# First attention on float16 pairs in 32-row tiles of TensorE, with unread full-array products at set places

### What is the reference?

```python
def reference(x, ...):
    x = x + 0.5 * _L0_ffn_ref(_layernorm(x), ...)     # spline-weight gated FFN
    x = x + _L0_attn_ref(_layernorm(x), ...)          # the attention of this change
    x = x + 0.5 * _L0_ffn_ref(_layernorm(x), ...)
    x = x + 0.5 * _L1_ffn_ref(_layernorm(x), ...)     # ternary-weight gated FFN
    x = x + _L1_attn_ref(_layernorm(x), ...)          # 16 heads of 128, 4 key groups
    x = x + 0.5 * _L1_ffn_ref(_layernorm(x), ...)
    return x

def _L0_attn_ref(hidden_states, Wq, Wk, Wv, Wo, learnable_bias, softmax_offset):
    # B=1, S=1024, Dm=256, H=32 heads of D=8, float32
    q = (hidden_states @ Wq.T).reshape(B, S, H, D)    # k, v in the same way
    q = _apply_rope(q, cos, sin)
    k = _apply_rope(k, cos, sin)
    scores = jnp.einsum('bhid,bhjd->bhij', q, k) * scale
    bias = jnp.where(in_band, learnable_bias[:, jnp.clip(diag, 0, MAX_BIAS_LENGTH - 1)], 0.0)
    scores = scores + bias[None]                      # band: 0 <= i - j < 128
    scores = jnp.where(causal[None, None], scores, -jnp.inf)
    m = jnp.maximum(jnp.max(scores, axis=-1), off)
    p = jnp.exp(scores - m[..., None])
    denom = jnp.sum(p, axis=-1) + jnp.exp(off - m)
    out = jnp.einsum('bhij,bhjd->bhid', p, v) / denom[..., None]
    return out.transpose(0, 2, 1, 3).reshape(B, S, Dm) @ Wo.T
```

### What was edited?

Each head has 32 rows of its own in one tile: 24 rows of part products (three of the products of two float16 parts of query and key), two rows for the maximum, in float16. All eight groups' queries and keys stay in memory. The first look contracts 24 rows and the second 26, with head h in the array's rows 32h to 32h+31, and the order of the first look alternates between two heads. The scores of two heads go into one pair of banks, and one exponential reads both. The maximum is split into two parts. Long unread products (`keep_clock`) are issued ahead of the scores of units 0, 4 and 5 of a group, in the numbers of `FILL`, and three after each pair of the first units. The value products stay as they were.

```diff
-TWO_ONES = struct.unpack("f", struct.pack("I", 0x3F803F80))[0]
+TWO_ONES = struct.unpack("f", struct.pack("I", 0x3C003C00))[0]
...
-QK_ROWS = 72
+QK_ROWS = 3 * D0
...
-        MT3 = z("MT3", [3 * GH, 2, S], BF16)
+        MTR = z("MTR", [2 * GH, 2, HALF], F16)
+        z.at = zone_z + 4096
         oS = z("oS", [P, S], F32)
         zone_kt = z.at
-        KT3 = z("KT3", [P, 3, GH, S], BF16)
-        QT0 = z("QT0", [P, GH, S], BF16)
+        K4 = z("K4", [P, NG, S], F16)
+        Q4 = z("Q4", [P, NG, S], F16)
...
-        M3 = z("M3", [P, TB, GH, 3], BF16)
-        mt = [z(f"mt{i}", [P, TB, GH], F32) for i in range(3)]
+        M2 = z("M2", [P, TB, GH, 2], F16)
+        mt = [z(f"mt{i}", [P, TB, GH], F32) for i in range(2)]
...
-        parts = z("parts", [P, 4, 3, 2, HALF], BF16)
+        parts = z("parts", [P, 4, 2, 2, HALF], F16)
...
+        qk_dram = nc.dram_tensor("qk_dram", (2, 3, D0, H0, S), F16, kind="Internal").ap()
+
+
+        PART_OF_ROW = ((0, 1, 0), (0, 0, 1))
+        SCORE_ROWS = QK_ROWS + 2
+
+        def head_rows(tile, g, h, rows, lo, n):
+            return tile[32 * h:32 * h + rows, g, lo:lo + n]
...
-        LOOK1 += [(g, h, k) for g in range(1, NG) for lo, hi in ((0, 4), (4, N1)) for h in range(GH) for k in range(lo, hi)]
+        LOOK_ORDER = ((0, 3, 1, 2), tuple(range(4, N1)))
+        LOOK1 += [(g, h, k) for g in range(1, NG) for order in LOOK_ORDER
+                  for h0 in range(0, GH, 2) for k in order for h in (h0, h0 + 1)]
+
+        def half_ends(g):
+            return (LOOK_ORDER[0][-1] if g else 3, N1 - 1)
...
-        def score_tiles(u):
-
-            i0, ni = unit_columns(u)
-            return [(0, 1), (2, 3)] if 2 * ni <= HALF else [(0,), (1,), (2,), (3,)]
-
-        first2 = [sum(len(score_tiles(v)) for v in range(u)) for u in range(NU + 1)]
-        N2 = first2[NU]
-        LEAD, LEAD_FIRST, EARLY_PAIRS = 0, 6, 14
+        N2 = 2 * NU
+        LEAD, LEAD_FIRST, EARLY_PAIRS = 0, 6, 16
...
-        def at_s2(g, u, k):
-
-            return N2 * g + first2[u] + k
-
-        SCORE_BANKS = (2, 3, 4, 6)
-        FIRST_TILES = first2[4]
-
-        def score_bank(i2):
-            return bank[SCORE_BANKS[2 + i2 % 2 if i2 < FIRST_TILES else i2 % 4]]
+        def at_s2(g, u, p):
+
+            return N2 * g + 2 * u + p
+
+        FIRST_TILES = 2 * 4
+        FILL = {0: 2, 4: 4, 5: 2}
+
+        def score_pair(i2):
+            return pair[2 if i2 < FIRST_TILES else 1 + i2 % 2]
...
-        RING_BANKS = (0, 1, 5)
+        RING_BANKS = (0, 1, 6)
...
-        M_OPS = 6
+        M_OPS = 4
...
             def write_part(u, q):
                 side, half = UNITS[u]
-                dst = qk_dram[side, q, :, :, HALF * half:HALF * (half + 1)].rearrange("(b d) h t -> (d h) b t", b=2)
-                sp.dma_start(dst, parts[:, u, q, :, :]).then_inc(qk_out[half], 16)
-
-            def load_heads(g, cols, done):
-
-                heads = slice(GH * g, GH * (g + 1))
-                to_q = queries(g)
-                for r in range(3):
-                    src = qk_dram[1, :, :, heads, cols].rearrange("a j h t -> (a j) h t")
-                    sp.dma_start(KT3[24 * r:24 * (r + 1), g % 3, :, cols], src).then_inc(done, 16)
-                    n = D0 * (3 - r)
-                    src = qk_dram[0, r:3, :, heads, cols].rearrange("a j h t -> (a j) h t")
-                    sp.dma_start(to_q[24 * r:24 * r + n, :, cols], src).then_inc(done, 16)
-                    if r:
-                        src = qk_dram[0, 0:r, :, heads, cols].rearrange("a j h t -> (a j) h t")
-                        sp.dma_start(to_q[24 * r + n:24 * (r + 1), :, cols], src).then_inc(done, 16)
-
-            def load_group(g):
-                if g == 1:
-                    sp.wait_ge(s["v_mm"], TB // 2)
-                if g in (1, 2):
-                    sp.wait_ge(s["pads"], 2 * g + 2)
-                if g >= 3:
-                    sp.wait_ge(s["s2"], N2 * (g - 2))
-                load_heads(g, slice(0, S), qk_in[g % 3])
+                for a in range(3):
+                    if PART_OF_ROW[side][a] == q:
+                        dst = qk_dram[side, a, :, :, HALF * half:HALF * (half + 1)].rearrange("(b d) h t -> (d h) b t", b=2)
+                        sp.dma_start(dst, parts[:, u, q, :, :]).then_inc(qk_out[half], 16)
+
+            def load_heads(first, last, cols, done):
+
+                for h in range(GH):
+                    for side, tile in enumerate((Q4, K4)):
+                        src = qk_dram[side, :, :, GH * first + h:GH * (last - 1) + h + 1:GH, cols].rearrange("a j g t -> (a j) g t")
+                        sp.dma_start(tile[32 * h:32 * h + QK_ROWS, first:last, cols], src).then_inc(done, 16)
...
+                    sp.dma_start(Q4[32 * h + QK_ROWS:32 * h + SCORE_ROWS, g, HALF * half:HALF * (half + 1)], MTR[2 * h:2 * h + 2, half, :]).then_inc(m_in[half], 16)
...
-                load_heads(0, slice(HALF * half, HALF * (half + 1)), (qk_first, qk_in[0])[half])
+                load_heads(0, 1, slice(HALF * half, HALF * (half + 1)), (qk_first, qk_in[0])[half])
             maxima_rows(0, 0)
-            load_group(1)
+            load_heads(1, 2, slice(0, S), qk_in[1])
+            load_heads(2, NG, slice(0, S), qk_in[2])
...
-            pad_rows(0)
-            pool.wait_ge(s["pads"], 2)
+            pool.memset(K4[:, :, :].bitcast(F32), TWO_ONES).then_inc(s["pads"], 1)
+            pool.wait_ge(s["pads"], 1)
...
-                    for u in (2 * half, 2 * half + 1):
-                        act.wait_ge(s["p_r1"], u + 1)
-                        copy(parts[:, u, 1, :, :], rt[:, u, :, :]).then_inc(s["p_mid"], 1)
...
+                copy(MTR[:, half, :], ring_bank(("m", g, half)).bitcast(F16)[0:2 * GH, 0:HALF]).then_inc(s["m_ev"], 1)
...
-                        for k, hs in enumerate(score_tiles(u)):
-                            i2 = at_s2(g, u, k)
+                        for p in range(2):
+                            i2 = at_s2(g, u, p)
                             act.wait_ge(s["s2"], i2 + 1)
-                            src = score_bank(i2)[:, 0:len(hs) * ni].rearrange("p (h n) -> p h n", h=len(hs))
-                            act.activation(PT[:, n % 4, hs[0]:hs[-1] + 1, 0:ni], src, ACT.Exp).then_inc(s["s2_exp"], 1)
-                            if k == 1 and UNITS2[u][1] == 0 and n:
-                                output_copy(n)
+                            src = score_pair(i2)[:, :].rearrange("p (h n) -> p h n", h=2)[:, :, 0:ni]
+                            act.activation(PT[:, n % 4, 2 * p:2 * p + 2, 0:ni], src, ACT.Exp).then_inc(s["s2_exp"], 1)
+                        if UNITS2[u][1] == 0 and n:
+                            output_copy(n)
...
-                pe.matmul(ring_bank(use)[:, 0:nj], queries(g)[0:ROWS, h, P * ib:P * (ib + 1)], KT3[0:ROWS, g % 3, h, j0:j0 + nj],
+                pe.matmul(ring_bank(use)[:, 0:nj], head_rows(Q4, g, h, QK_ROWS, P * ib, P), head_rows(K4, g, h, QK_ROWS, j0, nj),
...
-            def look2(g, u, k):
+            def look2(g, u, p):
                 i0, ni = unit_columns(u)
-                i2 = at_s2(g, u, k)
-                if (g, u, k) == (0, 4, 0):
+                i2 = at_s2(g, u, p)
+                jb = UNITS2[u][1]
+                if i2 == FIRST_TILES:
                     pe.wait_ge(s["s1_max"], GH * N1)
-                    keep_clock(score_bank(i2), 12)
-                if UNITS2[u][1] == 0 and k == 0:
+                    keep_clock(score_pair(i2)[:, 0:HALF], 12)
+                elif u in FILL and p == 0 and i2 > FIRST_TILES:
+                    pe.wait_ge(s["s2_exp"], i2 - 1)
+                    keep_clock(score_pair(i2)[:, 0:HALF], FILL[u])
+                if jb == 0 and p == 0:
                     pe.wait_ge(m_in[UNITS2[u][0]], 16 * GH * (g + 1))
-                if i2 < 2:
+                if i2 == 0:
                     pe.wait_ge(s["s1_max"], 16)
                     pe.wait_ge(s["m_ev"], 1)
-                elif i2 < FIRST_TILES:
+                elif i2 <= FIRST_TILES + 1:
+                    pe.wait_ge(s["s2_exp"], min(i2, FIRST_TILES))
+                else:
                     pe.wait_ge(s["s2_exp"], i2 - 1)
-                elif i2 < FIRST_TILES + 2:
-                    pe.wait_ge(s["s1_max"], GH * N1)
-                else:
-                    pe.wait_ge(s["s2_exp"], i2 - 3)
-                jb = UNITS2[u][1]
-                for j, h in enumerate(score_tiles(u)[k]):
-                    ins = pe.matmul(score_bank(i2)[:, ni * j:ni * (j + 1)], KT3[:, g % 3, h, P * jb:P * (jb + 1)],
-                                    queries(g)[:, h, i0:i0 + ni], start=(j == 0), stop=True, skip_group_check=True)
+                for j in range(2):
+                    h = 2 * p + j
+                    ins = pe.matmul(score_pair(i2)[:, HALF * j:HALF * j + ni], head_rows(K4, g, h, SCORE_ROWS, P * jb, P),
+                                    head_rows(Q4, g, h, SCORE_ROWS, i0, ni), start=True, stop=True, skip_group_check=True)
```

(111 more changed lines are left out.)

22 lines of the change are left out of this document (3 added, 19 removed).

### What did one profiled run look like?

The page is one execution under the profiler, slowest core; times in us unless marked ns, Lnnn a source line. Parts: engine busy times, 40 slices in busy tenths (PEclk is TensorE's granted clock), DMA queues, the critical chain, the costliest instruction groups (busy, mean ns, idle before and its releaser), DMA issues. The chain is left out here.

```text
span 955.6 us, 19582 instructions
## 1 busy us (share of the span) xinstructions
PE 876.2 (92%) x7334; PEld 465.2 (49%) x7334; DVE 731.0 (76%) x1675; ACT 601.4 (63%) x1230; POOL 173.4 (18%) x131
## 2 busy tenths in 40 slices
PE   3999889999999999999998887899999999998797
PEld 2344433344344334345544443566666666665444
DVE  7857877788888888735457876699899899898655
ACT  5534323566666667674635645798888888887264
POOL 4010130023432451400002530000000000000154
PEclk9999979999999999999999999899999999999999
DMA  5020342542552451011210100578878777777101
GB/s 122 1 89 3 109 120 51 96 71 61 107 94 57 92 97 42 13 68 47 88 45 0 45 1 1 97 140 123 139 128 147 126 142 131 135 137 133 24 1 45
DMA packets 176918, 75.60 MB, mean 79 GB/s; under 512 B 154648, under 2 KB 172744, under 8 KB 175304
## 3 DMA queue, kind: packets, MB, share of 16 engines
q1 hardware_dynamic: 176824, 74.36, 39.2%
HBM read 30.53 MB, written 5.85 MB: 38 GB/s over the span
## 5 line engine op out<-in xcount | busy, mean ns | idle before, releaser
L1025 ACT ACTIVATE PT<-bank 128x512 f32<-128x512 f32 (+2 forms) x320 | 154.4, 559 | 101.5 <-PE bank L1436 81.6
L1927 DVE CUSTOM_DVE_ANT_0 bank<-bank,stripS 128x128 f32<-128x128 f32 (+1 forms) x224 | 130.0, 605 | 28.0 <-PE bank L1360 27.0
L1631 PE MATMUL pair<-KH,QH 128*128 128x512 f16 (+3 forms) x576 | 116.1, 329 | 10.3 <-ACT P L1106 8.8
L1674 PE MATMUL bank<-PT,VH 128*128 128x128 f16 x1728 | 118.4, 220 | 3.5 <-DMA PT<-PS 3.4
L1674 PEld LDWEIGHTS bank<-PT,VH 128*128 128x128 f16 x1728 | 104.9, 99 | 20.7 <-DMA PT<-PS 4.9
L2091 DVE SCALAR_TENSOR_TENSOR PS<-P,rec,PS 128x1024 f16<-128x1024 f32 (+7 forms) x128 | 103.6, 810 | 13.8 <-ACT PS L1126 10.2
L1360 PE MATMUL bank<-KT,QT 96*128 96x512 bf16 (+2 forms) x336 | 103.0, 331 | 10.4 <-DVE MX L1927 8.5
L782 POOL TENSOR_TENSOR rstd<-veps,mhalf 128x4 f32<-128x4 f32 x12 | 12.3, 1022 | 518.5 <-DVE veps L1781 518.5
L1126 ACT ACTIVATE PS<-P,rec 128x1024 f16<-128x1024 f32 (+7 forms) x128 | 98.0, 766 | 7.2 <-DMA PT<-PS 3.6
L2066 DVE TENSOR_REDUCE mx<-pair 128x1 f32<-128x1024 f32 (+7 forms) x128 | 96.2, 752 | 7.4 <-PE pair L1633 5.4
L1417 PE MATMUL bank<-QT,KT 128*128 128x512 bf16 (+3 forms) x384 | 96.8, 327 | 3.0 <-ACT PT L1025 2.1
(11 more groups left out here) (186 smaller groups left out, 1623.7 us busy)
## 6 DMA issues: line engine op xcount, KB each, us to landing
KT<-qk_dram SPq DMA_DIRECT2D x21, 192.0 KB
stripS<-band_rows SPq DMA_DIRECT2D x28, 128.0 KB, 2.1
qk_dram<-parts SPq DMA_DIRECT2D x12, 256.0 KB, 2.2
stripT<-seq_dram SPq DMA_DIRECT2D x27, 88.0 KB, 8.4
q_raw<-w_gu SPq DMA_DIRECT2D x4, 512.0 KB, 10.5
w_raw<-w_dense SPq DMA_DIRECT2D x2, 1024.0 KB, 6.8
w_raw<-w_q SPq DMA_DIRECT2D x2, 1024.0 KB, 4.8
PT<-PS SPq DMA_TRANSPOSE x128, 3.7
```

The costliest lines, as they stand in the source:

```text
L1025: act.activation(PT[:, n % 4, hs[0]:hs[-1] + 1, 0:ni], src, ACT.Exp).then_inc(s["s2_exp"], 1)
L1631: ins = pe.matmul(out, QH1[:, h % 2, l, P * ib:P * (ib + 1)], KH1[:, r, h // (H1 // GR), HALF * c:HALF * c + nj], start=(i == 0), stop=(i ...
L1674: ins = pe.matmul(to, VH1[:, l, jb, DH * grp:DH * (grp + 1)], turned_block(m, r, jb), start=(jb == 0 and i == 0), stop=(jb == nb - 1 and i ...
L1927: dve.tensor_tensor_reduce(out, out, stripS[:, h, HALF - nj:HALF], 1.0, LOWEST, ALU.add, ALU.max, mx).then_inc(s["s1_max"], 1)
```

### What were the times without the change?

| | before |
|---|---|
| median of 3 executions | 957.79 us (956.90 to 959.02) |
| profiled execution | 957.63 us |
| its span | 955.6 us |
| mean granted clock of TensorE | 0.987 |
| busy TensorE / VectorE / ScalarE | 876.2 / 731.0 / 601.4 us |
| DMA packets and bytes | 176918, 75.60 MB |

### What happened to the run time?

| | before | changed |
|---|---|---|
| median | 957.54 us (956.90 to 959.02, 4 executions) | 1017.18 us (1013.82 to 1023.39, 4 executions) |
| span of the profiled execution | 955.6 us | 1012.8 us |
| mean granted clock of TensorE | 0.987 | 0.912 |
| first to last exponential of the first attention (start) | 152.0 to 432.3 us | 143.5 to 484.6 us |

What follows compares the result with a forecast made beforehand. VectorE was to become the bound at about 31.5 us a group: seven groups give 17 us, the last 2 us, the part before attention about 4 us, so 957.8 - 23, about 935 us, with a range of 906 to 961 us.

Steps and rivals of the forecast that it cites:

- The step on the clock: First attention, TensorE: the 935 us sum put in no loss for the granted clock, 1.00 throughout attention before.
- the strongest way to the other side: Attention: 24-row products load the array lightly, half clock for a third of it, about 980 us; slower had 0.22.
- The step on products side by side: First attention: paired scores and a third of the first look run together, about 8 us a group less of TensorE.
- The step on VectorE as the new bound: First attention: VectorE becomes the bound, a group falling from 34 us to about 31.5 us, some waits kept.
- the first kind: Unread products ahead of units 0, 4 and 5: 8 of some 0.23 us give back about 1.8 us a group.
- The step on the load stage: Before attention: four VectorE subtractions of 1.22 us and four ScalarE copies of 1.06 us go, about 4 us.

Runs made afterwards that it cites:

- e6: The kernel before, with only the bias bands issued in two rounds in each unit instead of one: 967.52 us, 1.0105 times the kernel before.
- e5: Changed kernel with 128 rows contracted, no unread products ahead of units 0, 4 and 5, and bands in one round: 967.30 us, 1.0099 times the kernel before.
- e4: Changed kernel with all 128 rows contracted and no unread products ahead of units 0, 4 and 5, bands still in two rounds: 973.97 us (one execution).

### Why was the prediction wrong?

The forecast was 935 us, 23 us less. The measured time is 1017.2 us, 59.6 us more.

**The main cause is TensorE's clock, which falls from 1.00 to 0.50 in parts of seven of the eight groups when the score products use 24 or 26 rows of the array; with what running side by side gives taken off, it costs 32.7 of the 59.6 us.** The other 26.9 us are costs of the new order of work at a full clock. In the changed kernel the granted clock averages about 0.72 between 155 and 430 us (eleven stretches of 25 us, 0.50 to 1.00), where it was 1.00 before. With all 128 rows contracted in the changed kernel, and its schedule kept, the mean clock of the kernel is 0.989 and the time 984.5 us. With 24 and 26 rows kept, but all heads in the same rows, so that nothing runs side by side, the clock stays at 0.50 through most of the attention, TensorE is busy for 98 to 99% of two stretches of 25 us in it, and the kernel takes 1165.7 us (one execution). Whether it is the number of rows, or the 32-row tile that comes with it, no run separates. This is how the fall looks in the changed kernel, in stretches of 5 us:

```profile
core 0: us, PE busy (x) PEld busy (x) DVE busy (x) ACT busy (x) POOL busy (x), PEclk, DMA share, GB/s
...
325.00:330.00 5.00, 4.88 (x73) 1.91 (x70) 4.33 (x17) 2.73 (x5) 2.44 (x3) 1.00 0.18 47
330.00:335.00 5.00, 4.54 (x51) 1.45 (x47) 3.94 (x17) 3.40 (x6) 0.61 (x1) 1.00 0.35 119
335.00:340.00 5.00, 4.01 (x23) 1.27 (x25) 3.04 (x11) 1.67 (x2) 4.84 (x3) 0.65 0.00 0
...
360.00:365.00 5.00, 5.00 (x50) 1.35 (x50) 3.39 (x8) 2.91 (x5) 0.00 (x0) 0.50 0.01 3
```

TensorE was busy for 4.88 and 4.54 of 5 us just before the clock fell, so here the busy share gave no warning. Of the 56 stretches of 5 us between 150 and 430 us, 27 have 0.50 and 18 have 1.00; values between them, as 0.65 from 335 to 340 us, would fit stretches that hold a change of level. Nor does a high busy share keep the clock up: with all heads in the same rows TensorE was busy for 24.70 of 25 us at 0.50.

What one step at the low clock costs can be read from two timelines of TensorE in the changed kernel, at the full clock:

```profile
457.25 0.40 PE L1405 MATMUL pair<-stripT,flipb 96*32 96x256 bf16 x8
457.58 0.39 PE L1390 MATMUL pair<-Q,K 26*128 26x512 f16 x2
457.90 0.40 PE L1405 MATMUL pair<-stripT,flipb 96*32 96x256 bf16 x8
```

and at the low one:

```profile
359.38 0.62 PE L1405 MATMUL pair<-stripT,flipb 96*32 96x256 bf16 x8
359.93 0.40 PE L1390 MATMUL pair<-Q,K 26*128 26x256 f16 x2
...
360.67 0.62 PE L1405 MATMUL pair<-stripT,flipb 96*32 96x256 bf16 x8
```

Eight band products of 256 columns take 0.40 us at the full clock and 0.62 us at the low one. The group with a mean clock of 0.53 takes 53.0 us, where a group takes 38.0 us with 128 rows and a clock of 1.00.

**The step on the clock, which failed first.** The sum of 935 us put nothing for a fall of the clock: it left TensorE at 1.00, which is what all eleven stretches of 25 us between 155 and 430 us had before. The fall was named as the strongest way to the other side, about 980 us, with the low clock in a third of the attention, and a slower kernel had a chance of 0.22. By the stretches it was about 57% (a mean of 0.715 is 0.285 below full, out of 0.50). The runs bear that case out. The lower level is 0.50 of full: it is there in the profile before too, from 130 to 140 us, ahead of the attention (there behind a stretch, 125 to 130 us, in which TensorE was busy for 2.60 of 5 us), and in the changed kernel inside the attention. It came in part of seven of the eight groups, whose mean clocks are 0.86, 0.75, 0.79, 0.79, 0.77, 0.53 and 0.76; the last, with nine products of the first look left beside it, had 1.00. And it came with the few rows: with 128 rows, and all else but the running side by side as changed, all eleven stretches had 1.00. The lighter the load, taken as the rows that are driven, the lower was the mean clock of the kernel: 0.989 with 128 rows, 0.976 with short rows and 29 more full-array products a group, 0.912 as changed, with up to two heads' rows at once, and 0.809 with one head's. So the mechanism was right and was given as the less likely case. Of the 37 us that are missing even to the 980 us, the clock has about 10 us: short rows cost 32.7 us net, where that case has 22 us. The other 27 us are what the new order costs at a full clock, which neither case priced.

**The step on products side by side.** It held as a mechanism, at a smaller size. At the full clock two score products of 512 columns in different row tiles end together:

```profile
309.38 0.39 PE L1390 MATMUL pair<-Q,K 26*128 26x512 f16 x2
```

With 128 rows (here without the unread products in the groups) they run in sequence:

```profile
259.59 0.60 PE L1391 MATMUL pair<-Q,K 128*128 128x512 f16 x2
```

0.39 us against 0.60 us for the pair; one alone, with 128 rows, takes 0.38 us (at 258.79 us). The forecast had 8 us a group less of TensorE from this. With short rows and 29 more unread products a group, which brought the clock back in most stretches, the first looks and the score products were busy like this between 150 and 600 us:

```profile
L1331 PE MATMUL bank<-K,Q 24*128 24x512 f16 (+3 forms) x336 | 85.9, 337 | 8.2 <-DVE MX L1888 5.3 <-DVE MX L1899 0.9 <-DVE MX L1890 0.4
...
L1390 PE MATMUL pair<-Q,K 26*128 26x512 f16 (+3 forms) x378 | 58.6, 338 | 0.0
```

With 128 rows they had 93.8 and 93.0 us. That is 5.3 us a group less: 4.3 us of the scores, and 1.0 us of the first looks. That most of those found no partner is likely, as they wait for banks that VectorE frees one by one, but it was not tested. What it was worth in time can only be estimated: a group takes 38.0 us with 128 rows, and 40.4 us with short rows and 29 more unread products. The eight of them that were taken out of the kernel with 128 rows were worth 1.3 us, or 0.16 us each; at that price 29 make 4.7 us and running side by side gave 2.3 us a group. At the 0.27 us for which each kept TensorE busy (61 of them, 16.6 us) 29 make 7.9 us, and it gave 5.5 us.

**The step on VectorE as the new bound.** The forecast was 31.5 us a group, from a VectorE busy for 83 to 86% of each stretch; that holds for two of its three stretches, and in the third, in the last group, it was busy for 7.48 of 25 us. Even with the clock full, no variant of the new schedule came under the 34.3 us of before: 36.7 us with 128 rows and no unread products in the groups, 35.5 us with the bands in one round as well. VectorE's idle time ahead of its maxima rose from 28.0 us in the whole kernel before to 80.3 us in the whole changed kernel:

```profile
L1927 DVE CUSTOM_DVE_ANT_0 bank<-bank,stripS 128x128 f32<-128x128 f32 (+1 forms) x224 | 130.0, 605 | 28.0 <-PE bank L1360 27.0
```

```profile
L1888 DVE CUSTOM_DVE_ANT_0 bank<-bank,stripS 128x512 f32<-128x512 f32 (+2 forms) x224 | 129.4, 611 | 80.3 <-PE bank L1331 79.4
```

It was still 41.2 us at the full clock, with 128 rows and no unread products in the groups. So VectorE did not become the bound: it waited for TensorE's products. The runs show two costs of the new order on TensorE.

- It issues the bias bands in two rounds in a unit (a block of 128 keys with one half of the queries, twelve in a group), where the kernel before has one. The prediction did not price that. Between products on the whole array and 96-row products on 32 columns TensorE's weight loads stand idle (17.1 us over the attention before, 34.8 us when the kernel before was given two rounds alone, at a cost of 9.8 us of kernel time (e6); taking the second round out of the 128-row kernel gave back 6.7 us, e5). The idle time goes with the number of rounds, at 0.26 to 0.30 us a wait: 17.1 us in 65 waits before and 19.4 us in 66 with 128 rows and one round (e5), 35.0 us in 125 with 128 rows and two (e4), and 35.1 us in 117 in the kernel before with two (e6). What the engine does in that time no run shows.
- It adds unread products. Those ahead of units 0, 4 and 5 cost 10.5 us where the clock is full. 24 more stand in the first units. The prediction had the first kind, at 1.8 us a group against 1.3 us measured, and left out the second, whose cost was not measured by itself.

**The step on the load stage.** 4 us were forecast, and the first exponential came 8.5 us earlier (some 4 us of it may be a difference between runs: in the profile before the clock was 0.73 from 125 to 150 us, and 0.93 in that of e6, with the same code there). But it was given back at once: the maxima of the second group are taken up at 189.6 us before and at 188.4 us after, and with 128 rows, where the clock is full, at 191.0 us, or 189.0 us without the unread products in the groups. In those first units the change has one pair of banks for the scores, which waits for each exponential, and three unread products behind every pair of heads. Which of the two takes it back was not tried.

**How the 59.6 us add up**, by differences of medians: 16.4 us for the new layout and order with 128 rows and without unread products in the groups (one execution; of which two rounds of bands are 6.7 us), 10.5 us for those unread products, and 32.7 us for short rows, that is the lost clock less what running side by side gives. With one round of bands, 128 rows and none of those unread products the kernel takes 967.3 us, still 9.6 us more than before. Its group takes 35.5 us against 34.3 us, which is 8 us over seven groups, while what the load stage gained is lost again in the first group. Where the 1.2 us a group go is left open. The pair of banks that is held for an exponential over two heads is a candidate, and was not tested by itself. The part behind the attention says nothing of the change: from the start of the last exponential to the end of the span it is 4.9 us longer in the changed kernel, and 4.1 us longer in the kernel before with two rounds of bands.

### What carries over to other kernels?

- Before small contractions are moved to 32-row tiles, ask what the few rows do to the clock (here 0.50 in parts of seven of eight groups), and not only what TensorE saves: price the case at the low clock for most of the stage, from rows of unchanged products, not for a third of it.
- Unread products that are to keep the clock cost time where TensorE does not wait: 10.5 us with 128 rows, where the attention had 1.00 without them too. They can cost nearly what the clock gives back: in the changed kernel, where TensorE is busy for 20.61 to 24.27 of each 25 us from 155 to 430 us, 29 more of them a group brought the mean clock from 0.912 to 0.976, and the time only from 1017.2 to 1012.1 us.
- Count how often a stage changes between whole-array and tiled products. A second round a unit, with the same work, cost 1.0% of this kernel.

### What did the runs show of the hardware?

- A TensorE that is busy for 24.70 of 25 us can run at a clock of 0.50, if its products are on 24 or 26 rows (with bands on 96 rows and value products on 128 between them). The same number of products on 128 rows, in the same order, kept 1.00.
- Two 26-row products of 512 columns on different row tiles, writing different banks, took 0.39 us together, against 0.60 us for two 128-row ones, both at a clock of 1.00.
- An unchanged product is a gauge of the clock: the float32 value products took 489 ns on average before, 621 ns in the changed kernel and 784 ns in the one with all heads in the same rows.
